# First attention of a two-layer block: a shorter tick pipeline, another order at its start, and another split of the key spreading

**Trace summary.** How to read it: one execution, slowest core, us unless ns; L and a number is a source line. 1 busy time by engine, 2 the same in 40 slices (tenths; PEclk the granted TensorE clock), 3 DMA queues, 4 the chain that set the end, 5 groups by cost and what they waited for, 6 DMA issues and landing times. The chain is left out here.

```text
span 399.4 us, 9285 instructions; the slowest of 8 cores (392.9 to 399.4 us)
## 1 busy us (share of the span) xinstructions
PE 346.2 (87%) x3548; PEld 273.5 (68%) x3548; DVE 276.0 (69%) x606; ACT 218.7 (55%) x414; POOL 165.2 (41%) x234
## 2 busy tenths in 40 slices
PE   1686996695998999967979998798999999999994
PEld 0334665474885788845878777586767788888884
DVE  4659779749879668847788545968855367665554
ACT  3745566447886679855444964545675465222220
POOL 4426669732532326515754632746953221000000
PEclk9968579779899999989877999999999999999999
DMA  7600000410000000019100001200211010000000
GB/s 165 209 2 1 2 3 0 139 37 1 2 1 0 2 0 2 2 38 302 36 2 2 3 2 25 86 1 4 67 41 37 19 53 1 2 2 26 2 0 29
DMA packets 4606, 13.43 MB, mean 34 GB/s; under 512 B 1289, under 2 KB 1426, under 8 KB 4306
## 3 DMA queue, kind: packets, MB, share of 16 engines
q1 hardware_dynamic: 4562, 12.84, 11.0%
HBM read 12.31 MB, written 0.52 MB: 32 GB/s over the span
## 5 line engine op out<-in xcount | busy, mean ns | idle before, releaser
L1953 ACT ACTIVATE kept_qT<-two_bank 128x512 f32<-128x512 f32 x32 | 19.0, 597 | 45.5 <-PE two_bank L45 45.5
L434 POOL TENSOR_TENSOR kept_x<-one_key_memory,kept_x 128x512 f32<-128x512 f32 x18 | 25.5, 1414 | 28.6 <-ACT one_key_memory L1024 26.4
L1784 DVE TENSOR_TENSOR kept_qT<-two_bank,kept_qT 128x512 f32<-128x512 f32 x32 | 21.8, 690 | 21.8 <-PE two_bank L45 19.8
L827 DVE SCALAR_TENSOR_TENSOR one_key_memory<-one_bank,one_up_b,one_key_memory 128x512 f32<-128x512 f32 x36 | 26.1, 747 | 14.7 <-ACT one_key_memory L1002 11.5
L43 PE MATMUL one_bank<-kept_xnT_high,one_up_high 128*128 128x512 f32 x72 | 30.9, 430 | 5.9 <-DVE one_key_memory L827 5.7
L1603 PEld LDWEIGHTS two_bank<-two_key_memory,kept_qT 128*128 128x128 f32 x256 | 30.6, 192 | 1.4 <-issue 0.3
L1603 PE MATMUL two_bank<-two_key_memory,kept_qT 128*128 128x128 f32 x256 | 31.2, 275 | 0.2 <-DVE kept_x L1797 0.2
L1002 ACT ACTIVATE one_key_memory<-one_bank,one_up_b 128x512 f32<-128x512 f32 x36 | 24.3, 696 | 11.3 <-PE one_bank L45 9.8
L44 PE MATMUL one_bank<-kept_xnT_low,one_up_high 128*128 128x512 f32 x72 | 29.2, 406 | 0.0
L45 PE MATMUL one_bank<-kept_xnT_high,one_up_low 128*128 128x512 f32 x72 | 29.2, 405 | 0.0
L43 PE MATMUL two_bank<-kept_xnT_high,two_up_high 128*128 128x512 f32 x64 | 26.6, 416 | 0.0
(11 more groups left out here) (329 smaller groups left out, 947.4 us busy)
## 6 DMA issues: line engine op xcount, KB each, us to landing
one_up<-in_up SPq DMA_DIRECT2D x3, 768.0 KB, 8.1
two_ao_memory<-in_up SPq DMA_DIRECT2D x4, 512.0 KB, 5.1
two_wout<-in_xout SPq DMA_DIRECT2D x1, 1024.0 KB, 11.7
two_key_memory<-in_down SPq DMA_DIRECT2D x1, 1024.0 KB, 5.9
one_down_memory<-in_down SPq DMA_DIRECT2D x1, 576.0 KB, 6.9
kept_x<-in_x SPq DMA_DIRECT2D x2, 256.0 KB, 6.7
one_r_memory<-in_ctxT SPq DMA_DIRECT2D x1, 512.0 KB, 8.9
two_causal<-in_causal SPq DMA_DIRECT2D x1, 512.0 KB, 3.6
```

The source lines that it names most:

```text
L434: pool.tensor_tensor(rows, weighed[:, n % RING], rows, ALU.add).then_inc(added, 1)
L827: dve.scalar_tensor_tensor(out=prod[:, m % R, hf, :], in0=bank[:, H_BANK + 2 * hf + 1, :], scalar=up_b[:, ei, 2 * hf + 1:2 * hf + 2], in1= ...
L1784: dve.tensor_tensor(hidden[:, m % RING, hf, :], bank[:, H_BANK + 2 * hf + 1, :], first[:, m % RING, hf, :], ALU.mult)\
L1953: act.activation(first[:, m % RING, hf, :], bank[:, H_BANK + 2 * hf, :], ACT.Silu).then_inc(first_ready, 1)
```

**Old kernel.**

| | before |
|---|---|
| time, median of 3 runs | 400.72 us (400.34 to 401.05) |
| profiled execution, its own time | 401.21 us |
| its span (slowest core) | 399.4 us (others 392.9 to 399.1) |
| busy over the span: PE / DVE / ACT / POOL | 346.2 / 276.0 / 218.7 / 165.2 us |
| granted TensorE clock, mean of that core | 0.931 |

**Task.**

```python
def _L0_attn_ref(x, Wq, bq, Wk, bk, Wv, bv, Wo, bo, phase, threshold, temperature):
    ...
    Q, K, V = three projections of x, by 16 heads of 8
    scores = jnp.einsum('bhqd,bhkd->bhqk', Q, K) / scale
    mask = _tpms_mask(L, phase, threshold, temperature)      # sigmoid of sines and cosines
    scores = scores + TPMS_WEIGHT * jnp.log(mask + 1e-06)[None]
    attn = jax.nn.softmax(scores, axis=-1)
    out = jnp.einsum('bhqk,bhkd->bhqd', attn, V)
    ...
    return out @ Wo + bo

x = x + _L0_attn_ref(_layernorm(x), ...)                      # first attention
x = x + _L0_xattn_ref(_layernorm(x), ctx, ctx)                # cross term: q * decaying sum of ctx*ctx
x = x + _L0_ffn_ref(_layernorm(x), ...)                       # 8 experts, best 2, and a shared one
x = x + _L1_attn_ref(...); x = x + _L1_xattn_ref(...); x = x + _L1_ffn_ref(...)
```

**Modification.**

- The pipeline of a tile is one tick shorter: the cross term in tick 5 instead of 6 (in the tick of its norm), the rows for the experts in tick 6 instead of 7, `BODY` 10 instead of 11. The first gate logits stay in tick 11, now one tick behind the first pass.
- On ScalarE the logarithms of the mask come ahead of the norms of the second half; a dummy exponential ahead of tick 0 loads the exponential's table.
- On TensorE the value projections of the first half come behind the first scores, those of the second half behind the second scores, and the second half's queries behind them; each half's values have a bank of their own.
- ScalarE evacuates all values (VectorE did half) and the second half's keys (VectorE did). The spreading of keys is one step per half: heads VectorE/ScalarE/GpSimd 4/1/3 in the first half (3/2/3 before) and 1/4/3 in the second (3/2/3 before).
- In the second layer the values of each half have a bank of their own too, and their projection waits for no evacuation.

```diff
-        BODY, LATER, ADD_LATER = 11, 3, 4
-        LOGITS = (BODY, BODY + 5)
+        BODY, LATER, ADD_LATER = 10, 3, 4
+        LOGITS = (BODY + 1, BODY + 5)
...
-        BY_DVE, BY_ACT, BY_POOL = (range(0, 2), range(2, 3), range(0, 2), range(2, 3)), \
-            (range(3, 4), range(4, 5), range(3, 4), range(4, 5)), (range(5, 6), range(6, HP), range(5, 6), range(6, HP))
+        BY_DVE, BY_ACT, BY_POOL = (range(0, 4), range(0, 1)), (range(4, 5), range(1, 5)), (range(5, HP), range(5, HP))
...
-            products = bank[copy, PT_BANK, :].rearrange("p (t g d) -> p t g d", g=HP, d=HD)
+            products = bank[copy, PT_BANK + s, :].rearrange("p (t g d) -> p t g d", g=HP, d=HD)
...
             spread_keys(0)
-            spread_keys(1)
-            at_ticks(pool, (7 + JT - 1, 1, lambda _: part_rows(JT - 1)), (6, NT, lambda i: expert_invert(pool, i)),
-                     (1, 2, lambda k: spread_keys(2 + k)), (0, NT, shift),
-                     (4, NT, lambda i: cross_invert(pool, i)), *late(7, lambda i: i == JT - 1 or part_rows(i)),
+            at_ticks(pool, (6 + JT - 1, 1, lambda _: part_rows(JT - 1)),
+                     (2, 1, lambda _: spread_keys(1)), (0, NT, shift), (5, NT, lambda i: expert_invert(pool, i)),
+                     (4, NT, lambda i: cross_invert(pool, i)), *late(6, lambda i: i == JT - 1 or part_rows(i)),
...
             turn_rows(0)
-            project(0)
+            project_keys(0)
+            project_queries(0)
             turn_rows(1)
-            at_ticks(pe, (0, NT, scores), (0, 1, lambda _: project(1)), (0, 1, bias_row), *each(LOGITS[:1], gate_logits),
+            at_ticks(pe, (0, NT, scores), (0, 1, lambda _: project_keys(1)), (0, 2, project_values), (1, 1, lambda _: project_queries(1)),
+                     (0, 1, bias_row), *each(LOGITS[:1], gate_logits),
                      (BODY, 2 * EX, hidden_products),
                      (4, JT, turn_outputs), (2, NT, turn_weights), (4 + JT, JT, lambda k: turn_outputs(JT + k)),
-                     (4, NT, project_outputs), (3, NT, weigh_values), *late(7, turn_front), (2, 2, turn_context),
+                     (4, NT, project_outputs), (3, NT, weigh_values), *late(6, turn_front), (2, 2, turn_context),
...
+            dve.tensor_copy(bv_wide[:, :], bv.broadcast_to([P, P])).then_inc(wide_ready, 1)
             keys(0)
             spread_keys(0)
-            spread_keys(1)
             scale_mask()
-            dve.tensor_copy(bv_wide[:, :], bv.broadcast_to([P, P])).then_inc(wide_ready, 1)
-            values(0)
-            at_ticks(dve, (4, NT, normalise), *each(LOGITS[:1], route_scores), (BODY, 2 * EX, products), (6, NT, cross), (0, NT, add_bias),
-                     (0, 1, lambda _: keys(1)), (1, 1, lambda _: values(1)),
+            at_ticks(dve, (4, NT, normalise), *each(LOGITS[:1], route_scores), (BODY, 2 * EX, products), (0, NT, add_bias), (5, NT, cross),
                      (BODY - 3, 3, lambda k: [part_up(UP_RING * k // 3 + n) for n in range(UP_RING // 3)]), (4, NT, residual),
-                     (2, 1, lambda _: [spread_keys(step) for step in (2, 3)]), (1, 1, bias_row), (0, 2, run_context),
+                     (2, 1, lambda _: spread_keys(1)), (1, 1, bias_row), (0, 2, run_context),
...
             mask_sigmoids()
             evacuate_rows(0)
+            mask_logarithms()
             normalise(1)
-            mask_logarithms()
             queries(0)
             spread_keys(0)
             evacuate_rows(1)
-            spread_keys(1)
-            values(0)
+
+            act.activation(warm[:, :], least[:, :], ACT.Exp)
             at_ticks(act, *each(LOGITS[:1], route_exponentials), (BODY, 2 * EX, body), (ASK, 1, lambda _: gate(2 * EX - 1)),
-                     (0, 1, lambda _: queries(1)), (1, 1, lambda _: values(1)), (1, NT - 1, exponentials),
-                     (4, NT, evacuate_outputs), (2, NT, evacuate_weights), (NT, 1, lambda _: exponentials(NT - 1)),
-                     (1, 2, lambda k: spread_keys(2 + k)), (0, 2, square_context), (2, 2, evacuate_context), *late(7, front),
-                     (3, UP_RING, part_up), (BODY + 1, EX - UP_RING, lambda k: part_up(UP_RING + k)), (5, NT, normalise_cross),
-                     *late(6, normalise_front), *each(LOGITS[1:], lambda _: route_exponentials(1), 1), *each(MIX, evacuate_mix),
+                     (0, 1, lambda _: keys(1)), (0, 1, lambda _: values(0)), (1, NT - 1, exponentials), (1, 1, lambda _: queries(1)),
+                     (1, 1, lambda _: values(1)),
+                     (4, NT, evacuate_outputs), (5, NT, normalise_cross), *late(6, normalise_front), (2, NT, evacuate_weights),
+                     (NT, 1, lambda _: exponentials(NT - 1)),
+                     (2, 1, lambda _: spread_keys(1)), (0, 2, square_context), (2, 2, evacuate_context), *late(6, front),
+                     (3, UP_RING, part_up), (BODY + 1, EX - UP_RING, lambda k: part_up(UP_RING + k)),
+                     *each(LOGITS[1:], lambda _: route_exponentials(1), 1), *each(MIX, evacuate_mix),
```

More of the change, by code:

```diff
@@ L276, in first_layer @@
             "warm_set", "warmed", "bound_ready", "factors_ready", "mask_done", "bias_ready", "xn_dve")
-        xn_ready, t_done, xnT_ready, q_done, q_ready, k_done, k_ready, v_done, values_dve, values_act, spread_dve, spread_act, \
+        xn_ready, t_done, xnT_ready, q_done, q_ready, k_done, k_ready, v_done, values_ready, spread_dve, spread_act, \
             spread_pool, bias_scaled = sems(
-                "xn_ready", "t_done", "xnT_ready", "q_done", "q_ready", "k_done", "k_ready", "v_done", "values_dve",
-                "values_act", "spread_dve", "spread_act", "spread_pool", "bias_scaled")
+                "xn_ready", "t_done", "xnT_ready", "q_done", "q_ready", "k_done", "k_ready", "v_done",
+                "values_ready", "spread_dve", "spread_act", "spread_pool", "bias_scaled")
         s_done, added_bias, topped, shifted_ready, e_ready, pt_done, pt_ready, o_done, inverted, out_ready = sems(
@@ L372, in _ @@
             for spread in (spread_dve, spread_act, spread_pool):
-                sp.wait_ge(spread, 4)
+                sp.wait_ge(spread, 2)
             sp.dma_start(down, io["down0"][:, :, :]).then_inc(down_in, 16)
@@ L392, in _, with spread_keys @@
             norm_invert(pool, 1)
-            def spread_keys(step):
-                s = step // 2
+            def spread_keys(s):
                 pool.wait_ge(k_ready, s + 1)
                 apart(pool, apart_pool)
-                for h in BY_POOL[step]:
+                for h in BY_POOL[s]:
                     last = pool.tensor_scalar(kblock[:, h, half(s)], k_all[:, half(s)], head_mask[:, h:h + 1], 0.0, ALU.mult, ALU.add)
@@ L486, in turn_rows, with project_keys @@
                 last.then_inc(t_done, 1)
-            def project(s):
+            def project_keys(s):
                 pe.wait_ge(xnT_ready, s + 1)
@@ L491, in project, with project_queries, project_values @@
                 pe.matmul(bank[:, K_BANK, :], wk, xnT0[:, s, :], start=True, stop=True).then_inc(k_done, 1)
+            def project_queries(s):
                 wait(pe, q_ready, s)
                 pe.matmul(bank[:, Q_BANK, :], wq, xnT0[:, s, :], start=True, stop=True).then_inc(q_done, 1)
-                wait(pe, values_dve, s)
-                wait(pe, values_act, s)
+            def project_values(s):
                 for b in range(B // 2):
                     for c in range(2):
-                        last = pe.matmul(bank[c * S:(c + 1) * S, PT_BANK, b * S:(b + 1) * S],
+                        last = pe.matmul(bank[c * S:(c + 1) * S, PT_BANK + s, b * S:(b + 1) * S],
                                          xnT0[:, s, b * S:(b + 1) * S], by_pair(wv)[:, :, c, :], start=True, stop=True, tile_position=(0, c * S))
@@ L507, in scores @@
                     for spread in (spread_dve, spread_act, spread_pool):
-                        pe.wait_ge(spread, 2 * (s + 1))
+                        pe.wait_ge(spread, s + 1)
                 if i == 0:
@@ L522, in turn_weights @@
                 if i == 0:
-                    pe.wait_ge(values_dve, 2)
-                    pe.wait_ge(values_act, 2)
+                    pe.wait_ge(values_ready, 2)
                 wait(pe, pt_ready, i)
@@ L718, in keys, with spread_keys @@
                 dve.tensor_scalar(k_all[:, half(s)], bank[:, K_BANK, :], bk, None, ALU.add).then_inc(k_ready, 1)
[L720 to L727, removed]
+            def spread_keys(s):
                 dve.wait_ge(k_ready, s + 1)
-                for h in BY_DVE[step]:
+                for h in BY_DVE[s]:
                     last = dve.tensor_scalar(kblock[:, h, half(s)], k_all[:, half(s)], head_mask[:, h:h + 1], None, ALU.mult)
@@ L932, in values, with spread_keys, keys @@
                 act.wait_ge(v_done, s + 1)
[L933 to L937, removed]
+                for c in range(2):
+                    into, products = values_of(s, c)
```

(12 more changed lines are left out.)

**Predicted.** TensorE was taken to bound the expert passes, and latency the ticks before them. Terms 2.3 + 2 + 4.9 + 1.9 - 1 - 1.5 = 8.6 us, shaded to 7.7, gave 393.0 us, range 389.0 to 397.5 us.

**After the run.** Change in run time: +1.0%.

The kernel after takes 404.70 us (median), the kernel before 400.53 us beside it. The ratio is 1.010 with a 95% interval of 1.0078 to 1.0121, so the change makes the kernel slower by about 4 us. (One of the four runs of the kernel after, 418.55 us, was a slow one, with the cores of one die at a lower granted clock, 0.85 to 0.89; it counts in the median but not in the ratio.) The profiled execution took 404.38 us, its slowest core 402.5 us (the others 397.8 to 401.9), with a mean granted clock of 0.940 on that core. Busy over the span: PE 342.6, DVE 272.7, ACT 222.0, POOL 162.3 us.

A forecast was written before the change was run, and what follows sets the result against it.

The forecast's parts named there:

- The start: First scores at the kernel's start: VectorE's four heads end last, near 18.2, instead of scores at 20.58; about 2.3 us sooner.
- 2 us more up to tick 4: Ticks 0 to 4: VectorE keeps one second-half head and loses evacuations, TensorE's own work stays; 2 us gained.
- A sooner first pass is passed on to the end nearly whole: Expert passes: TensorE sets the pace once they run, so an earlier first pass should reach the end nearly whole.
- The shorter pipeline: Ticks before the first pass: fourth tile's expert transpose takes the third's place, 4.9 us; logits leave ahead of it, 1.88 us.
- One more tile's attention among the first passes: First expert passes: one more tile's attention work falls there, where VectorE has little slack; charged 1.5 us.
- the logits, which come back one tick later: Gate logits, no longer ahead of the first pass, return one tick later; estimated cost 1 us.
- The other side: First passes meet the attention's tail, VectorE and ScalarE hold TensorE, lower clock lasts longer; about 403 us; chance of slower 0.08.

**Why the prediction was wrong.**

The main cause: taking a tick out of a tile's pipeline made the ticks that are left longer. (A tick is one round of all engines through their lists of stages, with another tile in each stage.) The cross term came one tick nearer to the norm that it needs, and VectorE then waits within the tick for GpSimd and ScalarE, which make that norm. With the new start but the old pipeline the kernel took 396.94 us; with the cross term and the rows for the experts one tick sooner and the first expert pass still in tick 11 it took 406.12 us. Of these 9.2 us, 3.4 are the place behind the bias addition in VectorE's list (400.33 us with the cross term there and in its old tick) and 5.8 are the tick. Taken in the other order the tick costs 13.3 us (410.21 us with the cross term ahead of the bias addition) and the place gives 4.1 us back: the tick is the larger part either way. VectorE's wait for the row that ScalarE normalises rose with that tick by 5.7 us, from 1.9 to 7.6 us, in the trace of one core. The rows for the experts moved with it and were not tried apart, so a share of the 5.8 us can be theirs; with the cross term ahead of the bias addition, though, TensorE waits for these rows on no core, and there the tick costs the 13.3 us.

In the kernel after, where the first pass begins a tick sooner too, that wait is 4.0 us on the same core, and more of the loss shows as VectorE's wait for TensorE's products of the passes. In 36 to 95 us, in total, times and longest, first the kernel after and then the kernel with the new start alone:

```profile
DVE one_key_memory L819 <- PE one_bank L45: 8.4, 4, 3.0
```

```profile
DVE one_key_memory L819 <- PE one_bank L45: 2.4, 1, 2.4
```

**The start, predicted 2.3 us sooner, and 2 us more up to tick 4: right, and a little more.** VectorE's heads of the keys did end last, as predicted: on the slowest core they released the first scores at 17.68 us. The first scores began at 17.7 us instead of 19.9 us on the median core, 2.2 us sooner, and the first tile's output was normalised 5.0 us sooner (36.4 against 41.4 us). VectorE's part of the second half's keys fell to one head of 0.48 us. The start alone, without the shorter pipeline, made the kernel 396.94 us against 401.25 us.

**A sooner first pass is passed on to the end nearly whole: right where nothing else was changed.** With the start alone the first pass came 4.8 us sooner on the median core and the last pass 4.4 us sooner.

**The shorter pipeline, where the fourth tile's transpose for the experts was to move to the place of the third's, 4.9 us, and the logits to leave their place ahead of the first pass, 1.88 us: this step failed.** The two terms were 6.8 us of the sum and brought the first pass 0.4 us forward. The step took a tick's length for fixed and moved work from one tick to the one before. But in these traces a tick lasts as long as the chain of waits inside it, and the move put a longer chain inside. In the kernel before, the cross term's first norm has a tick between its end and its use. In the kernel after, a round of ticks 8 to 10 looks like this on the slowest core:

```profile
62.64 0.26 POOL L155 TENSOR_SCALAR one_cln_shift<-one_cln_moments,one_cln_rstd 128x1 f32<-128x1 f32 x1
...
63.00 0.49 ACT L184 ACTIVATE one_r_memory<-kept_x,one_cln_shift,one_cln_rstd 128x128 f32<-128x128 f32 x1 [0.16 <-POOL one_cln_shift L155]
...
63.53 0.29 DVE L765 TENSOR_TENSOR one_r_memory<-one_rT,one_r_memory 128x128 f32<-128x128 f32 x1 [1.53 <-ACT one_r_memory L184]
...
64.72 1.26 DVE L752 TENSOR_TENSOR one_up_low<-one_up,one_up_high 128x512 fp32r<-128x512 f32 x2
...
65.90 0.28 DVE L757 TENSOR_TENSOR kept_x<-one_bank,kept_x 128x128 f32<-128x128 f32 x1
...
67.03 0.19 POOL L152 TENSOR_SCALAR one_cln_spread<-one_cln_moments 128x1 f32<-128x1 f32 x1 [0.27 <-DVE one_cln_moments L143]
...
68.83 0.29 DVE L765 TENSOR_TENSOR one_r_memory<-one_rT,one_r_memory 128x128 f32<-128x128 f32 x1 [1.53 <-ACT one_r_memory L184]
```

GpSimd waits for VectorE's residual, ScalarE for GpSimd's norm, and VectorE for ScalarE's row, 1.53 us; between two cross terms VectorE also splits expert weights (L752) and adds the residual (L757): a round of 5.3 us (63.53 to 68.83). The normalisations of tiles 3 to 6 lie 18.8 us apart after the change, 14.1 us before and 15.5 us with the start alone (medians over the cores). The first pass came 5.2 us sooner than before (74.3 against 79.5 us), not 11.1 as the start's terms and these two add up to, and only 0.4 us sooner than with the start alone (74.7 us). Moving the residual out of this round does not shorten the ticks: with the residual put ahead of the cross term VectorE waits for ScalarE's row no more, but for the output projection, and the kernel took 410.03 us. So the wait for the row is where the longer chain shows and not all of it; an order of the lists in which the shorter pipeline pays was not found.

Part of the longer ticks is a collision. Timeline of the kernel after, slowest core, VectorE's two operations of a cross term beside GpSimd's addition of a bias to the rows (L416) and its shift of the scores (L403), and the second operation again one tick later, by itself:

```profile
55.52 1.26 POOL L416 TENSOR_TENSOR kept_x<-kept_x,one_brow 128x512 f32<-128x512 f32 x1
...
56.12 0.81 DVE L765 TENSOR_TENSOR one_r_memory<-one_rT,one_r_memory 128x128 f32<-128x128 f32 x1
...
56.74 1.95 POOL L403 TENSOR_TENSOR early_scored<-early_scored,one_top 128x1024 f32<-128x1024 f32 x1
56.96 1.87 DVE L767 TENSOR_TENSOR kept_x<-kept_x,one_r_memory 128x128 f32<-128x128 f32 x1
...
63.85 0.29 DVE L767 TENSOR_TENSOR kept_x<-kept_x,one_r_memory 128x128 f32<-128x128 f32 x1
```

The second operation takes 1.87 us where it takes 0.29 us alone, and ends 0.14 us behind the shift (58.83 against 58.69 us); the first takes 0.81 us and ends 0.15 us behind the addition (56.93 against 56.78 us). Behind the bias addition the cross term meets the shift of the scores that this bias addition has just made ready. With the cross term in its old tick and in this place the kernel took 400.33 us, 3.4 us more than with the old place. The sixteen operations of the cross term took 8.5 us there against 6.8 us (medians of the eight cores, in 30 to 100 us), so the collision itself accounts for 1.7 of the 3.4 us; the rest was not followed up. The Trainium skill, "SBUF — State Buffer", section "Who interferes with whom", says that a VectorE instruction with two inputs in SBUF contends with a GpSimd instruction that reads SBUF; the trace agrees, with these 1.87 us against 0.29.

**One more tile's attention among the first passes, charged with 1.5 us, and the logits, which come back one tick later for 1 us: mis-sized.** The first pass stands in TensorE's queue ahead of the last tile's weighted values, and its products stand in VectorE's list ahead of that tile's normalisation. Timeline of the kernel after, slowest core, with VectorE's waits for the halves of the first pass, the normalisation of the last tile, and the logits that wait for it:

```profile
75.58 0.75 DVE L819 SCALAR_TENSOR_TENSOR one_key_memory<-one_bank,one_up_b,one_key_memory 128x512 f32<-128x512 f32 x1 [2.98 <-PE one_bank L45]
...
78.09 0.75 DVE L819 SCALAR_TENSOR_TENSOR one_key_memory<-one_bank,one_up_b,one_key_memory 128x512 f32<-128x512 f32 x1 [1.76 <-PE one_bank L45]
...
81.47 0.22 DVE L736 RECIPROCAL one_inv<-one_bank 128x16 f32<-128x16 f32 x1
```

The last two normalisations lie 9.3 us apart after the change and 4.6 us before (medians). The logits then hold TensorE up ahead of the second pass, which begins 11.2 us behind the first instead of 5.6: 5.6 us for both terms together, where the sum had 2.5. So the pass won is nearly paid for: with the first pass back in tick 11 the kernel took 406.12 us against 404.70 us. The early pass is worth 1.4 us by the medians, and the intervals of the two ratios overlap.

**The other side.** The prediction's way to a slower kernel, 403 us, was that passes which start sooner meet the attention's tail, that VectorE and ScalarE hold TensorE up there, and that its clock is then granted at the lower level for longer. The number came near the 404.70 us, and both things happen. The clock shows it on the slowest core: from 78 to 81 us it is at the higher level while TensorE is busy for 1.88 of 3.00 us, and it falls to 1.2 GHz for the second pass.

```profile
78.00:81.00 3.00, 1.88 (x36) 1.45 (x35) 2.66 (x9) 1.49 (x5) 0.12 (x1) 1.00 0.00 0
81.50:87.50 6.00, 5.33 (x17) 4.59 (x18) 1.46 (x6) 0.92 (x2) 1.88 (x6) 0.50 0.00 0
```

But this is not the main cause, since the kernel with the first pass back in tick 11 is no faster (406.12 us). Nor is the stretch at 1.2 GHz ahead of that: the granted clock in 55 to 75 us was 0.54 in the kernel after and 0.52 in the kernel with the cross term in its old tick behind the bias addition (means of the eight cores), and that kernel took 400.33 us. What the second pass at 1.2 GHz cost was not measured apart.

**What to carry to other kernels.**

A software pipeline's ticks have no fixed length: before taking a tick out, write down for each stage what it needs from the tick before, and see which engines would have to answer within one tick. Here a value that passes through three engines did better with a whole tick of distance: without it the wait grew by 5.7 us, and the tick taken out brought the first pass only 0.4 us forward. A wait that is moved away can come back on another engine's result, so judge such a move by the length of the tick and not by the wait alone. Where a change has a part that shortens a start and a part that shortens a pipeline, time them apart: here the first gained 4.3 us and the second lost more than that.

**What the runs showed of the hardware that was not expected.**

A small VectorE operation of two SBUF inputs (128x128) went from 0.29 us to some 2 us where it met GpSimd's 1.90 us shift, and ended about 0.15 us behind it (1.87 us in the kernel after, 2.00 us with the old tick and the cross term behind the bias addition). The stretch in which TensorE runs at 1.2 GHz moves with the order of work: on one core (core 5) the window 55 to 75 us had a granted clock of 0.67 in the kernel before and 0.50 with the new start alone, while the window 36 to 55 us went from 0.77 to 1.00; the time from first to last instruction fell all the same, from 398.7 to 391.6 us on that core.
